# Sixteen-edge chunks, unbounded row gathers, reordered products and a one-step 0/1 matrix in a two-layer graph kernel

**Profiler page.** The page is one execution under the profiler, slowest core; times in us unless marked ns, Lnnn a source line. Parts: engine busy times, 40 slices in busy tenths (PEclk is TensorE's granted clock), DMA queues, the critical chain, the costliest instruction groups (busy, mean ns, idle before and its releaser), DMA issues.

```text
span 3141.2 us, 39011 instructions
## 1 busy us (share of the span) xinstructions
PE 2122.2 (68%) x12518; PEld 1333.5 (42%) x12518; DVE 1295.7 (41%) x2408; ACT 415.7 (13%) x1081; POOL 2353.9 (75%) x2221
## 2 busy tenths in 40 slices
PE   0488898898987566665666666666665666666664
PEld 0478788887876222232222222222322222222222
DVE  6677767777765022233222233222223222233223
ACT  4133332333321000000000000000000000000000
POOL 7777777777773777777777777777777777777773
PEclk9899999999998788888888888887889888888887
DMA  7566766666673333333333333333333333333332
GB/s 224 182 204 206 224 208 206 216 206 221 207 223 92 104 106 105 106 106 106 106 106 102 106 106 107 106 105 105 105 105 105 106 106 102 104 107 106 106 106 49
DMA packets 241502, 424.97 MB, mean 135 GB/s; under 512 B 77516, under 2 KB 172383, under 8 KB 241468
## 3 DMA queue, kind: packets, MB, share of 16 engines
q0 software_dynamic: 109760, 302.51, 33.5%
q1 hardware_dynamic: 117596, 109.21, 11.1%
q10 hardware_dynamic: 14112, 12.85, 1.2%
HBM read 480.05 MB, written 12.87 MB: 157 GB/s over the span
## 4 chain that ended last, share of the span: by engine, by line
POOL 54%; issue 19%; PE 11%; DMA 8%; DVE 5%; POOLq 1%; DVEq 1%; ACT 1%; SPq 0%; ACTq 0%
POOL arena L558 44%; POOL arena L544 8%; DMA arena<-x_d,src_t 4%; PE segB L700 2%; PE segA L700 2%; PE hidA L635 2%; DMA arena<-attr_in,ell_idx 2%; DMA dst_t<-dst_s_in 2%; DVE arena L1121 1%; PE hidB L635 1%; PE zb L667 1%; POOL onehot L515 1%; POOLq L500 1%; DMA aggT<-dst_split_in,aggT 1%; DVE aggT L997 1%
## 5 line engine op out<-in xcount | busy, mean ns | idle before, releaser
L558 POOL DMA_INDIRECT arena<-x_d,src_t x1568 | 1614.4, 1030 | 522.9 <-issue 458.1
L700 PE MATMUL segB<-arena,onehot 128*32 128x256 f32 x1568 | 524.1, 495 | 394.8 <-DMA arena<-x_d,src_t 394.0
L700 PE MATMUL segA<-arena,onehot 128*32 128x256 f32 x1568 | 473.2, 456 | 366.1 <-DMA arena<-x_d,src_t 365.8
L544 POOL DMA_INDIRECT arena<-attr_in,ell_idx x392 | 550.6, 1405 | 151.1 <-issue 109.4
L700 PEld LDWEIGHTS segB<-arena,onehot 128*32 128x32 f32 x1568 | 197.1, 136 | 684.7 <-DMA arena<-x_d,src_t 383.7
L700 PEld LDWEIGHTS segA<-arena,onehot 128*32 128x32 f32 x1568 | 182.1, 126 | 627.1 <-DMA arena<-x_d,src_t 434.5
L1197 DVE TENSOR_TENSOR x2b<-zb,arena 128x256 f32<-128x256 f32 x49 | 20.8, 424 | 802.3 <-PE zb L741 802.3
L798 ACT ACTIVATE std<-mv,eps_col 128x1 f32<-128x1 f32 x196 | 57.7, 295 | 1505.4 <-DVE mv L1152 1505.3
L1121 DVE TENSOR_TENSOR arena<-arena 128x3072 f32<-128x3072 f32 x98 | 250.8, 2559 | 7.3
L667 PE MATMUL zb<-w0b,hT 128*128 128x256 f32 x784 | 180.1, 383 | 7.8 <-ACT hT L830 7.8
L1186 DVE TENSOR_TENSOR z<-hidA,arena 128x512 f32<-128x512 f32 x49 | 33.9, 691 | 318.8 <-PE hidA L727 318.8
(11 more groups left out here) (155 smaller groups left out, 2878.5 us busy)
## 6 DMA issues: line engine op xcount, KB each, us to landing
arena<-attr_in SPq DMA_DIRECT2D x98, 768.0 KB, 4.8
arena<-x_d,src_t POOLq DMA_INDIRECT x1568, 2.8
arena<-attr_in,ell_idx POOLq DMA_INDIRECT x392
xT_b<-xT_in SPq DMA_DIRECT2D x49, 128.0 KB
xn_b<-x_in SPq DMA_DIRECT2D x49, 128.0 KB
x_d<-out_b ACTq DMA_DIRECT2D x49, 128.0 KB
xn_b<-x_d SPq DMA_DIRECT2D x49, 128.0 KB, 2.3
y_out_d<-out_b ACTq DMA_DIRECT2D x49, 128.0 KB, 1.8
```

What stands on the lines that cost most here:

```text
L544: pool.indirect_dma_start(ell[s.par][:, j * CHUNK * EF:(j + 1) * CHUNK * EF], None, t["attr"], bass.IndirectOffsetOnAxis(ap=ell_idx[s.par] ...
L558: pool.indirect_dma_start(gath[g][:, c, :], None, x1_d, bass.IndirectOffsetOnAxis(ap=src_t[s.par][:, g * COLS + c:g * COLS + c + 1], axis= ...
L700: mm = pe.matmul(seg[half][q * WIN:(q + 1) * WIN, 0:D], onehot[s.par][:, g * COLS + c, :], gath[g][:, c, :], start=(c == 0), stop=(c == CO ...
```

**Old kernel.**

| | before |
|---|---|
| median of 3 | 3143.28 us (3142.29 to 3147.06) |
| the profiled execution's own time | 3143.11 us |
| its span | 3141.2 us |
| busy PE / DVE / ACT / POOL | 68% / 41% / 13% / 75% |
| first and last gather of chunks (layer one) | 90.1 us and 955.5 us |
| mean granted TensorE clock | 0.862 of 2.4 GHz |

**Task.**

```python
col = edge_index[1]
out1 = jax.ops.segment_sum(edge_attr, col, num_segments=n)
cnt = jax.ops.segment_sum(jnp.ones((edge_attr.shape[0], 1), edge_attr.dtype), col, num_segments=n)
out2 = jax.ops.segment_max(edge_attr, col, num_segments=n)
out2 = jnp.where(cnt > 0, out2, jnp.zeros_like(out2))
out3 = out1 / jnp.maximum(cnt, 1.0)
h = jnp.concatenate([x, out1, out2, out3, u[batch]], axis=1)
h = jax.nn.relu(h @ W1 + b1) @ W2 + b2            # hidden 1024
x = _layernorm(x + h + x)
...
msgs = v[src] * edge_weight[:, None]
agg = jax.ops.segment_sum(msgs, dst, num_segments=v.shape[0])
h = agg + epsilon * v
h = jax.nn.relu(_layer_norm(h @ w1.T + b1, g1, beta1))   # hidden 512
h = jax.nn.relu(_layer_norm(h @ w2.T + b2, g2, beta2))
x = _layernorm(x + h)
```

**Modification.** Four things. (1) Chunks are of 16 edges, four of them a node instead of eight of 8; the slots stay 64. (2) The gathers of layer two no longer carry a bound on the row number. (3) In layer two the products of one half (four groups, which write to four column groups of 32) stand next to each other, tile by tile round the groups, behind one wait for all four groups' rows; the MLP's products stand ahead of each half, and `msg_ps` is raised by 4 once a half. (4) Layer one's 0/1 matrix is made by VectorE, with a subtraction and a comparison; GpSimd's and ScalarE's parts of it go.

```diff
-CHUNK = 8
-FULL = 7
+CHUNK = 16
+FULL = 3
...
-                    last_row = wait_for_bound(msg_ps, (s.i - 1) * GROUPS + g + 1, NP - 1)
+                    wait_for_bound(msg_ps, (s.i - 1) * GROUPS + g + 1, NP - 1)
                     for c in range(COLS):
                         pool.indirect_dma_start(gath[g][:, c, :], None, x1_d,
                                                 bass.IndirectOffsetOnAxis(
-                                                    ap=src_t[s.par][:, g * COLS + c:g * COLS + c + 1], axis=0),
-                                                bounds_check=last_row, oob_is_err=False
+                                                    ap=src_t[s.par][:, g * COLS + c:g * COLS + c + 1], axis=0)
                                                 ).then_inc(gath_in[g], 16)
...
-                if not s.last():
-                    distances(s.next())
...
+            def messages(s, half):
+
+                wait(pe, msg_copied, s.i * 2 - 1 + half)
+                for g in range(half * 4, half * 4 + 4):
+                    pe.wait_ge(gath_in[g], s.i * 16 * COLS + 16 * COLS)
                 for c in range(COLS):
-                    mm = pe.matmul(seg[half][q * WIN:(q + 1) * WIN, 0:D], onehot[s.par][:, g * COLS + c, :],
-                                   gath[g][:, c, :], start=(c == 0), stop=(c == COLS - 1))
-                mm.then_inc(msg_ps, 1)
+                    for q in range(4):
+                        g = half * 4 + q
+                        mm = pe.matmul(seg[half][q * WIN:(q + 1) * WIN, 0:D], onehot[s.par][:, g * COLS + c, :],
+                                       gath[g][:, c, :], start=(c == 0), stop=(c == COLS - 1))
+                mm.then_inc(msg_ps, 4)
...
+                if m is not None:
+                    turn_x1(m)
+                    first1(m)
+                messages(s, 0)
+                if m is not None:
+                    turn_h1(m)
+                    second1(m)
+                messages(s, 1)
                 turn_messages(s)
...
-                if not s.last():
-                    window_matrix(s.next())
...
+            def window_matrix(s):
+
+                dve.wait_ge(dst_in[s.par], s.uses * 16 + 16)
+                tt(dloc[:, :].rearrange("p (g c) -> p g c", c=COLS),
+                   dst_t[s.par][:, :].rearrange("p (g c) -> p g c", c=COLS),
+                   base_f[:, bass.ds(s.i * GROUPS, GROUPS)].unsqueeze(2).to_broadcast([P, GROUPS, COLS]),
+                   ALU.subtract).then_inc(dist_ready, 1)
+                settle()
+
+                wait(dve, seg_ps, (s.i - 1) * 2)
+                tt(onehot[s.par][:, :, :], dloc[:, :].unsqueeze(2).to_broadcast([P, TILES, WIN]),
+                   iota_f[:, 0:WIN].unsqueeze(1).to_broadcast([P, TILES, WIN]), ALU.is_equal).then_inc(onehot_ready, 1)
...
-                for left in (CHUNK // 2, CHUNK // 4):
+                for left in (CHUNK // 2, CHUNK // 4, CHUNK // 8):
                     tt(rows[:, :, 0:left * EF], rows[:, :, 0:left * EF], rows[:, :, left * EF:2 * left * EF], ALU.max)
                     settle()
...
-                for left in (4, 2):
-                    tt(chunk_max[:, 0:left, :], chunk_max[:, 0:left, :], chunk_max[:, left:2 * left, :], ALU.max)
-                    settle()
+                tt(chunk_max[:, 0:2, :], chunk_max[:, 0:2, :], chunk_max[:, 2:4, :], ALU.max)
+                settle()
...
                     selection(s.next(), select_ready)
+                    window_matrix(s.next())
```

More of the change, by code:

```diff
@@ L236, in build @@
         iota_i = early(WIDE, dt=I32)
-        eights_i = early(CHUNK, dt=I32)
-        eights_f = early(CHUNK)
+        chunks_i = early(CHUNK, dt=I32)
+        chunks_f = early(CHUNK)
         limit_i = early(BLOCKS - 1, 1, I32)
@@ L263, in build @@
         full_f = early(BLOCKS * FULL).rearrange("p (b j) -> p b j", j=FULL)
+        by_slot = early(BLOCKS * CHUNK).rearrange("p (b j) -> p b j", j=CHUNK)
         flat, room, taken[0] = z1, HID1, 0
         skipped = early(BLOCKS * FULL).rearrange("p (b j) -> p b j", j=FULL)
-        flat, room, taken[0] = chunk_max[:, :, :].rearrange("p j f -> p (j f)"), (FULL + 1) * EF, 0
-        by_slot = early(BLOCKS * CHUNK).rearrange("p (b j) -> p b j", j=CHUNK)
         taken[0] = 0
@@ L313, in build @@
         onehot_ready, seg_ps, seg_added = sem("onehot_ready"), sem("seg_ps"), sem("seg_added")
-        dst_float, dst_local, select_ready = sem("dst_float"), sem("dst_local"), sem("select_ready")
-        dist_ready, dist_squared = sem("dist_ready"), sem("dist_squared")
+        select_ready, dist_ready = sem("select_ready"), sem("dist_ready")
         sums_copied, sumsT_ps = sem("sums_copied"), sem("sumsT_ps")
@@ L478, in _ @@
             pool.iota(iota_i, pattern=[[1, WIDE]], base=0, channel_multiplier=0).then_inc(consts_ready, 1)
-            pool.iota(eights_i, pattern=[[CHUNK, CHUNK]], base=0, channel_multiplier=0).then_inc(consts_ready, 1)
+            pool.iota(chunks_i, pattern=[[CHUNK, CHUNK]], base=0, channel_multiplier=0).then_inc(consts_ready, 1)
             pool.iota(limit_i, pattern=[[STEP, BLOCKS - 1]], base=2 * STEP, channel_multiplier=0).then_inc(consts_ready, 1)
@@ L501, in wait_for_bound @@
                 return pool.snap(bound, min_val=0, max_val=last_row)
[L503 to L519, removed]
             for b in range(BLOCKS):
@@ L529, in _ @@
                                         ).then_inc(fine_in[b % FINE_RING], 16)
-            pool.wait_ge(tables_ready, 1)
-            distances(at(0))
             def phase1(s, m):
@@ L689, in last1 @@
                 second(m)
[L691 to L698, removed]
-                for c in range(COLS):
-                    mm = pe.matmul(seg[half][q * WIN:(q + 1) * WIN, 0:D], onehot[s.par][:, g * COLS + c, :],
-                                   gath[g][:, c, :], start=(c == 0), stop=(c == COLS - 1))
-                mm.then_inc(msg_ps, 1)
+            def messages(s, half):
+                wait(pe, msg_copied, s.i * 2 - 1 + half)
+                for g in range(half * 4, half * 4 + 4):
+                    pe.wait_ge(gath_in[g], s.i * 16 * COLS + 16 * COLS)
+                for c in range(COLS):
+                    for q in range(4):
[3 more added lines that the diff above has]
+                mm.then_inc(msg_ps, 4)
             def turn_messages(s):
@@ L840, in store_x1 @@
                 act.dma_start(x1_d[bass.ds(m.i * P, P), :], out_b[m.par][:, :]).then_inc(x1_out[m.par], 16)
[L842 to L849, removed]
             def phase1(s, m):
@@ L926, in _ @@
             with act.If(is_fast(act)):
-                window_matrix(at(0))
                 pipelined(act, phase1, each(lambda m: block0(m, True)))
@@ L971, in window_check @@
                 dve.wait_ge(consts_ready, 4)
-                dve.tensor_copy(eights_f, eights_i)
+                dve.tensor_copy(chunks_f, chunks_i)
                 dve.tensor_copy(limit_f, limit_i)
@@ L1027, in _ @@
             tt(full_f, deg.unsqueeze(2).to_broadcast([P, BLOCKS, FULL]),
-               eights_f[:, 1:CHUNK].unsqueeze(1).to_broadcast([P, BLOCKS, FULL]), ALU.is_gt)
+               chunks_f[:, 1:FULL + 1].unsqueeze(1).to_broadcast([P, BLOCKS, FULL]), ALU.is_gt)
             ts(rinv[:, :], deg, 1.0, None, ALU.max)
@@ L1038, in _ @@
             tt(idx_f[:, :, 0:FULL], start[:, 0:BLOCKS].unsqueeze(2).to_broadcast([P, BLOCKS, FULL]),
-               eights_f[:, 0:FULL].unsqueeze(1).to_broadcast([P, BLOCKS, FULL]), ALU.add)
+               chunks_f[:, 0:FULL].unsqueeze(1).to_broadcast([P, BLOCKS, FULL]), ALU.add)
             ts(skipped, full_f, -SKIP, SKIP, ALU.mult, ALU.add)
@@ L1056, in _ @@
             ts(full_cap[:, :, :], full_f, 0.5, 2.0, ALU.subtract, ALU.mult)
-            ts(eights_f, eights_f, 1.0 / CHUNK, None, ALU.mult)
+            ts(chunks_f, chunks_f, 1.0 / CHUNK, None, ALU.mult)
             settle()
@@ L1060, in _ @@
             tt(by_slot, idx_f[:, :, FULL:FULL + 1].to_broadcast([P, BLOCKS, CHUNK]),
-               eights_f.unsqueeze(1).to_broadcast([P, BLOCKS, CHUNK]), ALU.add)
+               chunks_f.unsqueeze(1).to_broadcast([P, BLOCKS, CHUNK]), ALU.add)
             settle()
@@ L1288, in _ @@
                 selection(at(0), select_ready)
+                window_matrix(at(0))
                 dve.memset(out1T[:, :], 0.0)
```

**Forecast.** It took GpSimd and TensorE to hold each other up in layer one and GpSimd's gathers to set layer two. Gains of 50 and 45 us gave 3143 - 50 - 45 = 3048 us, range 2880 to 3110 us.

**Outcome.** The kernel now needs 4.7% less time.

The kernel went from 3145.17 us (3142.29 to 3151.10, four executions) to 2998.14 us (2995.66 to 3000.24, four executions): ratio 0.953, 95% interval 0.9512 to 0.9547, so 4.7% faster. The profiled execution has a span of 2994.6 us, against 3141.2 us.

What follows compares the result with a forecast made beforehand.

Steps and rivals of the forecast that it cites:

- who held GpSimd up: Layer one: GpSimd and TensorE hold each other up, TensorE busy 15.6 us of a 17.7 us step, GpSimd 13.9 us plus gaps.
- VectorE would only tie with TensorE: Layer one: VectorE gains a 1.2 us comparison, a small subtraction and some 0.4 us for masks, and nearly ties with TensorE.
- sets the layer's length: Layer two: GpSimd never rests; 1568 gathers of 1.03 us with 0.33 us before each fill 2137 of 2180 us.
- The price of a gather without the bound: Layer two: 0.03 us less a gather, about 45 us, a wide guess between nothing and 10%, about 160 us.
- its own largest terms: Layer one's gain of about 50 us, and layer two's about 160 us if a gather gets 10% cheaper without the bound.
- The 16.7: Layer one: the step time in us taken for after the change, from 17.7, a gain of 1.0 x 49 = about 50 us.
- GpSimd's work was what had to shrink: Layer one: halved gathers take about 7 us a step off GpSimd, and its 1.9 us subtraction goes away.
- 0.4 us a step: Layer one: what the wider masks add to VectorE's work, some 0.4 us.
- Products round the column groups: forecast nothing: Layer two: TensorE's products, busy 63%, are off the path, so putting them round the column groups gains nothing by itself.
- The way to end slower: Layer one: VectorE's matrix delays TensorE's sums 1 us a step while the bound is free, about 3190 us; chance slower 0.06.

**Why the prediction was right, and what it mis-sized.**

The forecast was 3048 us with a range of 2880 to 3110 us and faster at 0.88; the kernel took 2998 us, ratio 0.953. The direction held, and in layer two the mechanism; one term there was half its size. In layer one the sum came out, but two of its readings did not hold: who held GpSimd up, and that VectorE would only tie with TensorE.

**The main cause: cheaper gathers in layer two, 88 of the 147 us.** GpSimd issues 1568 gathers there one after another and sets the layer's length, as forecast. The price of a gather without the bound was guessed at 0.03 us less, 45 us in all, between "nothing" and 10%, since no row of the kernel before showed it. The mean gather fell from 1030 to 973 ns (the median from 1009 to 949), 1568 x 0.057 = 89 us against 88.3 measured in the stretch. With the bound taken off alone the shortest gather went from 1005 to 956 ns, the stretch of gathers got 84.2 us shorter, and the kernel took 3059 us, ratio 0.9702. This is the mis-sized term. The range covered the miss with room to spare: its lower end of 2880 us lies 53 us below what its own largest terms give (3143 - 50 - 160 = 2933 us).

**A second part of the gather's price was not foreseen.** With the matrix moved to VectorE alone and the bound kept, the shortest gather in layer two went from 1005 to 992 ns and its stretch shrank by 14.5 us, though the matrix belongs to layer one. The two parts, 49 and 13 ns, add up to about the 60 ns of the whole change. The 13 is not a fixed price: with the bound off, putting GpSimd's part of the matrix back raised the shortest gather by 7 ns, from 945 to 952. Why a gather gets cheaper when other code leaves GpSimd's program was not found: no run changed the code of GpSimd without its work.

**Layer one: forecast 50 us less, measured 53; in mid-layer a step went from 17.9 to 16.8 us, against a forecast of 17.7 to 16.7.** The 16.7 was taken and not worked out, so that it hit is partly luck. That GpSimd's work was what had to shrink is right, but the forecast also said that GpSimd and TensorE hold each other up, and that is not how the trace reads. The trace shows no idle time of GpSimd that ends by TensorE. This is GpSimd's account in the kernel before over 29 steps of 520 us (count, then busy us and mean ns, then idle us before, with releasers):

```profile
L544 POOL DMA_INDIRECT arena<-attr_in,ell_idx x234 | 329.3, 1407 | 89.0 <-issue 64.4 <-POOL ell_idx L537 24.5
L515 POOL TENSOR_TENSOR onehot<-dloc,iota_f 128x1024 f32<-128x1024 f32 x29 | 55.9, 1927 | 6.6 <-POOL dloc L508 6.6
L537 POOL CAST ell_idx<-idx_f 128x8 int32 x29 | 8.8, 303 | 11.9 <-POOL onehot L515 11.9
L508 POOL TENSOR_TENSOR dloc<-dloc,base_f 128x32 f32<-128x32 f32 x29 | 7.3, 251 | 5.5 <-POOL dloc L506 5.5
L506 POOL CAST dloc<-dst_t 128x32 f32<-128x32 int32 x29 | 6.4, 221 | 0.1
```

Busy and idle add up to 520.8 us of 520, and the trace puts no idle time down to another engine: GpSimd's sequence of instructions fills the layer. Its busy share of 78% hid that.

Not all of this busy time is its own work, though. A gather of chunks takes 1.005 us at least and 1.407 in the mean, and the long ones are held by VectorE. This is one step of the same stretch: two gathers from the timeline, and the two steps of VectorE's maxima beside them from the chain (start us, length us):

```profile
609.94 2.99 POOL L544 DMA_INDIRECT arena<-attr_in,ell_idx  x1 [0.31 <-issue]
613.23 1.53 POOL L544 DMA_INDIRECT arena<-attr_in,ell_idx  x1 [0.30 <-issue]
...
608.69 3.36 DVE arena L1121
612.12 1.76 DVE arena L1121
```

The first gather began inside the 3.36 us maximum and ended 0.88 us behind its end; the second did the same with the 1.76 us one. Over the 29 steps 68 of 233 recorded gathers took over 1.15 us. Every one of them ended 0.88 to 0.91 us behind the end of one of VectorE's maxima or of its mask, operations of two inputs, and together they took 89 us longer than at their shortest, 3.1 us a step. VectorE in turn waited 69 us in this stretch for rows of these gathers. So GpSimd and VectorE held each other up, not GpSimd and TensorE. This is read from the times in the trace; no run kept the gathers and took the maxima away. After the change, with fewer gathers that mostly start behind the long maxima, the mean is 1.083 us. The same stretch then reads:

```profile
L520 POOL DMA_INDIRECT arena<-attr_in,ell_idx x123 | 133.2, 1083 | 56.4 <-issue 29.9 <-POOL ell_idx L513 26.4
L513 POOL CAST ell_idx<-idx_f 128x4 int32 x30 | 10.4, 347 | 309.2 <-DVE chunk_max L1093 309.2
```

GpSimd now waits 309 us for VectorE, and VectorE's chain of maxima, sums, matrix and norm sets the step, though VectorE is busy for only 84% of it. Leaving out one 1.76 us VectorE operation of that chain took 87.9 us off layer one, 1.79 us a step.

**The forecast had VectorE nearly tie with TensorE. VectorE became the limit outright, and that is why the two parts of the layer do not add up.** TensorE alone would allow at least 1.8 us less a step: all of the operation left out came back as time. Chunks of 16 alone took 69 us off layer one, the matrix on VectorE alone 73 us, both together 53 us. Either part alone frees GpSimd enough; the second only adds to VectorE.
- The wider chunks add 384 elements of masks and maxima. VectorE's operations on the maxima, by their means, take 9.11 us a step with chunks of 8 and 9.50 with 16; 49 x 0.39 = 19 us, and the stretches of the two kernels with the matrix on VectorE differ by 19.7 us. The forecast put 0.4 us a step on this, and that was right.
- The matrix on VectorE costs it 1.23 + 0.18 us a step, but the matrix on GpSimd costs it too: with chunks of 16 and the matrix on GpSimd, VectorE's small operations beside the subtraction are stretched, one of 0.26 to 1.85 us, the mean of that line from 0.28 to 0.83 us and of the one before it from 0.36 to 0.61. With the other lines near them this comes to some 1.2 us a step, by the means, of the 1.4 saved. So putting the matrix back into the changed kernel wins only 14 us in layer one. The Trainium skill, "SBUF — State Buffer", section "Who interferes with whom", says that a VectorE operation with two inputs in SBUF contends with a GpSimd operation that reads SBUF, and calls such contention an exclusive lock. The trace agrees: the 1.85 us maximum, of two inputs in SBUF, began 0.18 us behind the 1.91 us subtraction and ended 0.12 us after it.

**Products round the column groups: forecast nothing, measured 0.4%.** Alone they took the kernel to a ratio of 0.996 (0.9949 to 0.9971), with TensorE's products down from 997 to some 350 us of busy time. The forecast that they lie off the path holds for all but those 13 us, which were seen on one chip; against the trace of the kernel before, taken elsewhere, it is 3.5 us. The Trainium skill, "TensorE: Matmul & The Clock Gate", Part 3 "Packing small matmuls — row/col tiling", states that products to different column groups run at the same time; the trace agrees, with a factor of 997.3 / 353.3 = 2.8 for four groups of 32 columns.

**The way to end slower** that the forecast named, the matrix behind the maxima holding up TensorE's sums by 1 us a step, did not come in that size: layer one got shorter. TensorE does wait there, 92.7 us in all, but within a step that is shorter than before (the products of the sums: busy us and mean ns, then idle us before):

```profile
L584 PE MATMUL segA<-arena,onehot 128*32 128x96 f32 x3136 | 86.4, 269 | 100.9 <-DVE onehot L1068 92.7
```

Left open: why a gather's shortest time moves by 7 to 13 ns with other code, and where the 0.4% of the products lies. Not tried: chunks of 8 with the other three parts, which by these stretches would save a further 20 us (an estimate: 858.7 - 839.0).

**What to carry to other kernels.**

Add an engine's busy and idle time over a stretch by what ended the idle: if all of it ends by the engine itself, that engine's instructions set the pace, however moderate its busy share. Then set each instruction's mean beside its shortest time: what lies between can be another engine's hold, which no wait shows; here it was 89 us of 520. When two edits relieve the same engine and both load the next one, measure each alone; here either alone beat both together in their layer, and the total for the whole change hid it. An operation that is repeated back to back 1568 times is worth a trial of every option it carries: taking the bound off, at some 50 ns each, made the kernel 3% faster.

**What the runs showed of the hardware.**

- An indirect gather of 128 rows of 1 KB costs GpSimd at least 1005 ns with a bound on the row number and 956 ns without, in otherwise the same program; between one and the next lies a gap of 0.30 us. In programs in which GpSimd made no part of the matrix the shortest was 992 and 945 ns.
- A gather of chunks is held by a VectorE operation of two inputs that is under way: all 68 gathers of over 1.15 us in 520 us ended 0.88 to 0.91 us behind the end of such an operation, and one took 2.99 us where the shortest takes 1.005. The other way round, a VectorE maximum of 0.26 us took 1.85 us beside a GpSimd subtraction of 1.91 us.
- The granted clock fell from 0.83 to 0.67 in layer two when the products were put round the column groups, TensorE's busy time going from 1199 to 628 us in 1900 us; in this layer, which TensorE doesn't set, the time did not rise.
